# Layer-one attention logits of a GAT block: source scores spread through a DRAM table instead of transposed with the mask

### What is the reference?

```python
def gat_layer(x, mask, W, a_src, a_dst, bias, concat):
    xl = (x @ W).reshape(B, N, H, F)
    asrc = jnp.einsum('bnhf,hf->bnh', xl, a_src)
    adst = jnp.einsum('bnhf,hf->bnh', xl, a_dst)
    e = jax.nn.leaky_relu(asrc[:, :, None, :] + adst[:, None, :, :], NEG_SLOPE)
    e = jnp.where(mask[..., None], e, NEG_INF)
    attn = jax.nn.softmax(e, axis=1)
    out = jnp.einsum('bsdh,bshf->bdhf', attn, xl)
    ...
    return out + bias

mask = (adj > 0) | jnp.eye(N, dtype=bool)[None]
h = jax.nn.elu(gat_layer(x, mask, W1, att_src1, att_dst1, b1, concat=True))
h = gat_layer(h, mask, W2, att_src2, att_dst2, b2, concat=False)
return _layernorm(x + h, axis=-1)
```

### Which lines change?

The four source scores of each node are copied from PSUM to SBUF, written by a DMA to a table in DRAM (2 KB for a graph), and read back by a second DMA that gives every partition the whole table row of its graph. TensorE transposes the mask alone, one tile instead of four. VectorE adds the spread scores and the turned mask, and ScalarE's four leaky ReLUs read that sum from SBUF instead of PSUM, with the same bias. GpSimd's masked addition of layer two is written as tensor_tensor instead of tensor_scalar. The order within `step(t)` of every engine is new, the stages behind the scores lie one or two steps later, and the store comes at step 14 instead of 13.

```diff
-        masked1 = sb("masked1", [P, 2, H, P])
+        score_table = nc.dram_tensor("score_table", (B, P, H), F32, kind="Internal").ap()
+        score = sb("score", [P, 3, H])
+        score_rows = sb("score_rows", [P, 3, P, H])
+        logit1 = sb("logit1", [P, 2, H, P])
...
-        ps_z1 = psum("ps_z1", [P, H, P])
+        ps_mask = psum("ps_mask", [P, P])
...
-        FIRST, STEPS = -2, B + STORE
+        FIRST, STEPS = -3, B + STORE
...
+            def spread_scores(g):
+                sp.wait_ge(scores_done, g + 1)
+                sp.dma_start(score_table[g], score[:, g % 3]).then_inc(table_in, 16)
+                sp.wait_ge(table_in, 16 * (g + 1))
+                sp.dma_start(score_rows[:, g % 3].rearrange("p n h -> p (n h)"),
+                             score_table[g].rearrange("n h -> (n h)").partition_broadcast(P)).then_inc(rows_in[g % 3], 16)
...
             def mask_scores2(g):
                 pool.wait_ge(xl2_done, g + 1)
-                nc.gpsimd.tensor_scalar(masked2[:, g % 2], mask[:, g % MR], xl2[:, g % 3, DO:DO + 1], 0.0,
-                                        ALU.add, ALU.add).then_inc(masked2_done, 1)
+                nc.gpsimd.tensor_tensor(masked2[:, g % 2], mask[:, g % MR], xl2[:, g % 3, DO:DO + 1].broadcast_to([P, P]),
+                                        ALU.add).then_inc(masked2_done, 1)
...
             def leaky1(g):
+                act.wait_ge(logit1_done, g + 1)
                 act.wait_ge(xl_done, g + 1)
-                act.wait_ge(z1_made, g + 1)
                 for h in range(H):
                     target = HH * F + HH + h % HH
-                    last = nc.scalar.activation(lrelu1[:, g % 3, h], ps_z1[:, h, :], ACT.Prelu,
+                    last = nc.scalar.activation(lrelu1[:, g % 3, h], logit1[:, g % 2, h], ACT.Prelu,
                                                 bias=xl[:, g % LR, h // HH, target:target + 1], alpha=NEG_SLOPE)
...
-            def mask_scores1(g):
-                source = ps_xl[:, :, HH * F:HH * F + HH].unsqueeze(3).broadcast_to([P, HG, HH, P])
-                every_head = mask[:, g % MR].unsqueeze(1).unsqueeze(1).broadcast_to([P, HG, HH, P])
-                dve.wait_ge(mask_done, g + 1)
+            def scores(g):
                 dve.wait_ge(xl_made, g + 1)
-                nc.vector.tensor_tensor(masked1[:, g % 2].rearrange("p (j h) n -> p j h n", j=HG), source, every_head,
-                                        ALU.add).then_inc(masked1_done, 1)
+                nc.vector.tensor_copy(score[:, g % 3].rearrange("p (j h) -> p j h", j=HG),
+                                      ps_xl[:, :, HH * F:HH * F + HH]).then_inc(scores_done, 1)
+
+            def logits1(g):
+                dve.wait_ge(mask_turned, g + 1)
+                dve.wait_ge(rows_in[g % 3], 16 * (g // 3 + 1))
+                nc.vector.tensor_tensor(logit1[:, g % 2], score_rows[:, g % 3].rearrange("p n h -> p h n"),
+                                        ps_mask[:].unsqueeze(1).broadcast_to([P, H, P]), ALU.add).then_inc(logit1_done, 1)
...
-            def logits1(g):
-                after(pe, lrelu1_done, g)
-                pe.wait_ge(masked1_done, g + 1)
-                for h in range(H):
-                    last = nc.tensor.transpose(ps_z1[:, h, :], masked1[:, g % 2, h], ident[:])
-                last.then_inc(z1_made, 1)
+            def mask_transpose(g):
+                after(pe, logit1_done, g)
+                pe.wait_ge(mask_done, g + 1)
+                nc.tensor.transpose(ps_mask[:], mask[:, g % MR], ident[:]).then_inc(mask_turned, 1)
```

More of the change, by code:

```diff
@@ L43, in gat_block_program @@
     RR = 8
-    STORE = 13
+    STORE = 14
     MR = 12
@@ L147, in gat_block_program @@
         adj_in = [sem(f"adj_in{k}") for k in range(RING // PAIR)]
+        table_in = sem("table_in")
+        rows_in = [sem(f"rows_in{k}") for k in range(3)]
         y_out = [sem(f"y_out{k}") for k in range(2)]
         xl_made = sem("xl_made")
-        z1_made = sem("z1_made")
+        mask_turned = sem("mask_turned")
         pT_made = sem("pT_made")
@@ L169, in gat_block_program @@
         xl_done = sem("xl_done")
-        masked1_done = sem("masked1_done")
+        scores_done = sem("scores_done")
+        logit1_done = sem("logit1_done")
         max1_done = sem("max1_done")
@@ L219, in store @@
                 sp.dma_start(out[q], y_sb[:, slot * PAIR:slot * PAIR + PAIR, :]).then_inc(y_out[slot], 16)
+            def spread_scores(g):
[4 more added lines that the diff above has]
+                             score_table[g].rearrange("n h -> (n h)").partition_broadcast(P)).then_inc(rows_in[g % 3], 16)
             def step(t):
+                if live(t):
+                    spread_scores(t)
                 if t % PAIR == 0 and live(t + 3 * PAIR):
@@ L224, in step @@
                     load_adj(t // PAIR + 3)
-                if t % PAIR == 0 and live(t - 4):
-                    load_x((t - 4) // PAIR)
+                if t % PAIR == 0 and live(t - 6):
+                    load_x((t - 6) // PAIR)
                 if (t - STORE) % PAIR == PAIR - 1 and live(t - STORE):
@@ L285, in step @@
                     low_x(t + 1)
+                if (t - 11) % PAIR == PAIR - 1 and live(t - 11):
+                    deviations((t - 11) // PAIR)
+                if live(t - 8):
+                    mask_scores2(t - 8)
+                if live(t + 2):
+                    high_x(t + 2)
                 if live(t - 4):
                     normalise(t - 4)
[L288 to L291, removed]
                 if live(t - 6):
                     low_h(t - 6)
-                if 2 <= t < 2 + H:
+                if 1 <= t < 1 + H:
                     pool.wait_ge(w2_hi_ready, 1)
-                    low_w2(slice(t - 2, t - 1), slice(0, DO))
-                if t == 2 + H:
+                    low_w2(slice(t - 1, t), slice(0, DO))
+                if t == 1 + H:
                     pool.wait_ge(w2_hi_ready, 2)
                     low_w2(slice(0, H), slice(DO, W2C))
-                if live(t - 7):
-                    mask_scores2(t - 7)
             nc.gpsimd.memset(ones[:], 1.0).then_inc(consts_ready, 1)
@@ L372, in step @@
             def step(t):
+                if live(t - 5):
+                    attn1T_out(t - 5)
+                if live(t - 6):
+                    high_h(t - 6)
+                if live(t - 3):
+                    exp1_first(t - 3)
+                if live(t - 9):
+                    prob2T_out(t - 9)
+                if live(t - 8):
+                    leaky2(t - 8)
                 if live(t - 3):
@@ L376, in step @@
                     expu_out(t - 5)
+                if live(t - 2):
+                    leaky1(t - 2)
                 if live(t - 8):
                     exp2(t - 8)
[L379 to L391, removed]
+                if t == 0:
                     act.wait_ge(w2_in, 16 * 2)
                     nc.scalar.copy(w2_hi[:, :, 0:DO], w2[:, :, 0:DO]).then_inc(w2_hi_ready, 1)
-                if t == 5:
+                if t == 4:
                     act.wait_ge(w2_scores_ready, 2 * H)
@@ L507, in step @@
             def step(t):
+                if live(t - 3):
+                    max1(t - 3)
+                if live(t - 10):
+                    moments_begin(t - 10)
+                if live(t + 3):
+                    make_mask(t + 3)
+                if live(t - 10):
+                    moments_end(t - 10)
+                if live(t - 12):
+                    layer_norm(t - 12)
                 if t == 7:
@@ L511, in step @@
                     xl2_out(t - 7)
+                if live(t):
+                    scores(t)
+                    xl_out(t)
+                if t == 0:
+                    dve.wait_ge(w2_in, 16 * 2)
+                if 0 <= t < H:
+                    layer2_scores(t)
+                if live(t - 2):
+                    logits1(t - 2)
+                if live(t - 8):
+                    max2(t - 8)
                 if live(t - 9):
                     invert2(t - 9)
[L514 to L523, removed]
                 if live(t - 3):
@@ L527, in step @@
                     residual(t - 9)
+                if (t - 10) % PAIR == PAIR - 1 and live(t - 10):
+                    variances((t - 10) // PAIR)
                 if live(t - 5):
                     elu(t - 5)
[L530 to L541, removed]
             dve.wait_ge(consts_ready, 6)
@@ L655, in step @@
             def step(t):
+                if t == 7:
+                    layer2_column_sums()
                 if live(t - 6):
-                    product2_first(t - 6)
+                    combine1(t - 6)
+                if live(t - 5):
+                    attn1_transpose(t - 5)
+                if live(t - 10):
+                    combine2(t - 10)
+                if live(t - 7):
+                    product2_first(t - 7)
                 if live(t):
                     product1_first(t)
+                if live(t - 7):
```

(11 more changed lines are left out.)

### What does the profiler show before the change?

The page is one execution under the profiler, slowest core; times in us unless marked ns, Lnnn a source line. Parts: engine busy times, 40 slices in busy tenths (PEclk is TensorE's granted clock), DMA queues, the critical chain, the costliest instruction groups (busy, mean ns, idle before and its releaser), DMA issues.

```text
span 369.1 us, 9297 instructions
## 1 busy us (share of the span) xinstructions
PE 355.5 (96%) x2882; PEld 347.7 (94%) x2882; DVE 326.1 (88%) x890; ACT 329.7 (89%) x1221; POOL 325.5 (88%) x623
## 2 busy tenths in 40 slices
PE   7898999999999999999999999999999999999982
PEld 7788999999999999999999999999999999999871
DVE  3986789899999989999998999999898999989895
ACT  2498999999999999999999999999999999999951
POOL 3787999999999999999999999999999999977971
PEclk9899999999999999999999999999999999999996
DMA  7632212333222232332213333222133211111012
GB/s 259 226 115 75 71 30 74 99 102 101 78 87 57 83 101 99 101 102 73 73 67 93 102 99 101 98 75 70 65 99 101 72 59 59 49 40 55 33 59 85
DMA packets 19856, 32.19 MB, mean 87 GB/s; under 512 B 2272, under 2 KB 6880, under 8 KB 19808
## 3 DMA queue, kind: packets, MB, share of 16 engines
q1 hardware_dynamic: 19104, 30.42, 26.0%
q10 hardware_dynamic: 704, 1.18, 0.9%
HBM read 23.20 MB, written 8.39 MB: 86 GB/s over the span
## 4 chain that ended last, share of the span: by engine, by line
PE 86%; DVE 5%; ACT 2%; issue 2%; DMA 2%; POOL 1%; POOLq 0%; DVEq 0%; ACTq 0%
PE ps_xl L584 24%; PE ps_xl L609 23%; PE ps_u L632 14%; PE ps_pT L578 7%; PE ps_z L645 7%; PE ps_l L605 7%; PE ps_l L639 2%; PE ps_z L653 2%; DMA w<-in_W_dram 2%; DVE prod L422 1%; ACT prob L341 1%; ACT lrelu L335 1%; DVE masked L465 1%; DVE resid L504 1%; DVE xl L440 0%
## 5 line engine op out<-in xcount | busy, mean ns | idle before, releaser
L276 POOL TENSOR_TENSOR hT_lo<-hT,hT_hi 128x256 fp32r<-128x256 f32 x128 | 92.7, 744 | 15.6 <-ACT hT_hi L346 15.4
L341 ACT ACTIVATE prob<-lrelu,negmax 128x128 f32<-128x128 f32 x256 | 102.4, 415 | 1.5 <-DVE negmax L481 1.5
L263 POOL TENSOR_SCALAR attn<-prob,rden 128x128 f32<-128x128 f32 x256 | 90.8, 371 | 2.8 <-DVE rden L497 2.8
L335 ACT ACTIVATE lrelu<-ps_z,xl 128x128 f32<-128x128 f32 x256 | 73.2, 374 | 7.5 <-PE ps_z L645 5.9
L632 PE MATMUL ps_u<-attn1T,xl 128*128 128x128 f32 x512 | 67.8, 275 | 0.0
L632 PEld LDWEIGHTS ps_u<-attn1T,xl 128*128 128x128 f32 x512 | 62.2, 192 | 0.3 <-DVE hT L476 0.2
L268 POOL TENSOR_SCALAR masked<-mask,xl 128x128 f32<-128x128 f32 x64 | 50.1, 783 | 8.6 <-DVE xl L437 8.6
L609 PE MATMUL ps_xl<-w_hi,hT_hi 128*128 128x258 f32 x256 | 53.2, 330 | 1.0 <-DVE xl L437 1.0
L341 ACT ACTIVATION_READ_ACCUMULATOR prob<-lrelu,negmax 128x1 f32 x256 | 53.8, 210 | 0.0
L504 DVE SCALAR_TENSOR_TENSOR resid<-ps_l,rden,x_sb 128x256 f32<-128x256 f32 x64 | 31.0, 484 | 24.6 <-PE ps_l L605 24.4
L251 POOL TENSOR_TENSOR xT_lo<-xT_sb,xT_hi 128x256 fp32r<-128x256 f32 x64 | 47.2, 737 | 2.1 <-DVE w_lo L554 1.9
(11 more groups left out here) (67 smaller groups left out, 846.2 us busy)
## 6 DMA issues: line engine op xcount, KB each, us to landing
xT_sb<-in_xT_dram SPq DMA_DIRECT2D x32, 256.0 KB, 2.7
x_sb<-in_x_dram SPq DMA_DIRECT2D x32, 256.0 KB, 2.7
out_dram<-y_sb SPq DMA_DIRECT2D x32, 256.0 KB, 2.2
adj_sb<-in_adj_dram SPq DMA_DIRECT2D x32, 128.0 KB, 2.1
w1T<-in_W1T_dram SPq DMA_DIRECT2D x1, 512.0 KB, 4.0
w<-in_W_dram ACTq DMA_DIRECT2D x1, 512.0 KB, 5.6
w<-in_W_dram SPq DMA_DIRECT2D x1, 512.0 KB, 7.7
att_all<-in_att_b_dram ACTq DMA_DIRECT2D x1, 384.0 KB, 8.7
```

The source lines that it names most:

```text
L263: last = nc.gpsimd.tensor_scalar(attn1[:, g % 3, h], prob1[:, g % 2, h], rden1[:, g % 3, h:h + 1], 1.0, ALU.mult, ALU.mult)
L276: last = nc.gpsimd.tensor_tensor(hT_lo[:, g % 2, heads], hT[:, g % 2, heads], hT_hi[:, g % 2, heads].bitcast(F32), ALU.subtract)
L335: last = nc.scalar.activation(lrelu1[:, g % 3, h], ps_z1[:, h, :], ACT.Prelu, bias=xl[:, g % LR, h // HH, target:target + 1], alpha=NEG_SLOPE)
L341: return nc.scalar.activation(prob1[:, b, h], lrelu1[:, g % 3, h], ACT.Exp, bias=negmax1[:, b, h:h + 1], accum_out=den1[:, b, h:h + 1])
```

### How fast was the old version?

| what | value |
| --- | --- |
| median of 3 runs | 372.51 us (371.24 to 372.61) |
| profiled execution: its time, and its span | 371.33 us, 369.1 us |
| TensorE matmul busy | 355.5 us, 96% |
| ScalarE busy | 329.7 us, 89% |
| VectorE busy | 326.1 us, 88% |
| GpSimd busy | 325.5 us, 88% |
| mean granted TensorE clock | 0.987 |
| mean DMA traffic | 87 GB/s |

### What did the forecast say?

TensorE set the 5.3 us step; after the change ScalarE would, at 5.12 us. Saving 0.19 us a step, 12 us over 64 graphs, less about 2 us for a deeper pipeline, takes 372.5 to 362 us, range 355 to 371.

### Did it help?

Slower: a run takes 23.4% more time than it did.

The changed kernel takes 458.09 us (median of 4 runs, 456.73 to 462.71), the kernel before 371.88 us in the same comparison: ratio 1.234, 95% interval 1.2248 to 1.2432. The profiled execution has a span of 455.0 us, 85.9 more than before.

What follows compares the result with a forecast made beforehand.

Steps and rivals of the forecast that it cites:

- The two DMAs have almost two steps to land and should stay hidden.: Score table write and row read through DRAM: almost two steps to land, so no time was added for them.
- TensorE loses three transposes, and ScalarE becomes the limit at about 5.1 us a step.: TensorE's step: 0.33 us goes, leaving about 4.98 us; ScalarE keeps all its work at 5.09 us and limits.
- the 5.12 forecast: Whole step: 5.12 us with three engines close together, 0.19 less than before, 12 us over 64 graphs.
- the 0.2 us allowed for: ScalarE's four leaky ReLUs reading SBUF instead of PSUM: up to 0.2 us may come on top.
- of the same size: VectorE's masked addition, 662 ns, traded for one of the same size plus a small copy: 0.1 us more.
- The strongest other way that I named: VectorE's addition reading with a four-element stride at half rate: 0.6 us more, 5.5 us step, about 386 us; slower 0.13.
- forecast at 4.95 us a step: VectorE's work per step: about 4.84 us before, estimated 0.1 us more for the new addition and small copy.
- The pipeline is one step deeper ... about 2 us comes back.: Fill and drain: the span beyond 64 periods is 29.3 us over 13 steps, so one more step costs about 2 us.
- hardly gets worse: GpSimd's masked addition for layer two becomes another operation, with hardly any added cost; GpSimd was about 5.00 us a step.

Runs made afterwards that it cites:

- Two edits that start the first leaky ReLUs 4.3 us earlier: Mask made one step ahead instead of three, first logits added before layer two's score columns, against eight slots with the table write ahead of the loads: 367.26 us.

### Why was the prediction wrong?

The prediction was 362 us, and the kernel took 458.09 us against 371.88 us before. **The main cause is the order of issue in SyncE's one program.** The change made SyncE write each graph's scores to DRAM, wait until they had landed, read them back, and only then issue the loads and the store. It also issued the store one step later than before. The profile shows VectorE waiting 84.0 us for stores that were issued too late. With eight output slots instead of four and the table write issued ahead of the loads, and the same traffic, the kernel took 372.34 us.

- **"The two DMAs have almost two steps to land and should stay hidden."** This is the step that failed. I compared only when the rows land with when they are needed, and took SyncE's own wait for nothing. In the changed kernel VectorE waited only 0.6 us for rows. But behind the new wait in SyncE's program stands the store, and VectorE's layer norm can't write into an output slot before the store of that slot has landed. With the store put back one step alone the kernel took 411.70 us. With eight output slots instead of four, and nothing else changed, it took 402.64 us, so this wait alone was worth 55 us. Then VectorE waited 32.4 us for the rows, so they were not hidden either.
- **Large transfers ahead of a small write.** With eight slots SyncE itself was the slowest, 11.09 us for two graphs. Its 2 KB write took 4.2 us to land, and 1.6 us when the loads were left out; that kernel took 373.59 us. With all the traffic kept, but the rows read one step after the write, it landed in 1.4 us, and the kernel took 371.78 us. Issuing the write ahead of the loads, instead of behind them, brought 402.64 us down to 372.34 us; it landed in 2.9 us, and the loads were issued during the wait. The page "DMA: Bandwidth & Descriptors" of the Trainium skill, section "Queues, rings and completion order", says that each DMA engine takes the descriptors of one queue in the order of its ring. The landing times agree with that; no run here put the write on another queue.
- **TensorE loses three transposes, and ScalarE becomes the limit at about 5.1 us a step.** Right, once the waits were gone. With the rows read one step after the table is written, ScalarE's timeline repeats every 5.07 us (203.87 to 208.94) instead of TensorE's 5.30, near the 5.12 forecast, and ScalarE is busy 159.04 of 160 us. The four leaky ReLUs from SBUF took 1.17 us up to the next instruction instead of 1.00, within the 0.2 us allowed for.
- **VectorE's new addition "of the same size".** Wrong as a term: 1082 ns instead of 662. The strongest other way that I named, the step of four elements, did happen, with about 0.4 us rather than 0.6 (and its 4.95 and 0.6 make 5.55 us a step, by the same sum some 390 us and not 386). It wasn't what made the kernel slow: with this addition kept, eight slots and the order of issue gave 372.34 us. That VectorE, forecast at 4.95 us a step, didn't become the limit was luck. The addition and the small copy cost it 36.5 us more in all, yet its total grew by only 12.4: two untouched operations became shorter, the layer norm (557 to 422 ns) and the addition of epsilon to the variances (466 to 159 ns). No term had that. An estimate without it, 4.84 us and 36.5 us over 64 steps, is 5.4 us a step. The step of 16 bytes is what costs: laid out without it the addition took 679 ns. The page "SBUF — State Buffer" of the Trainium skill, section "Door 1: The DMA port swizzle", tells of 16-byte lines in SBUF and a penalty for each access that goes to a new line. The two durations agree with that, and here a step of exactly four fp32 elements was not free.
- **"The pipeline is one step deeper ... about 2 us comes back."** Mis-sized. With eight slots and the order of issue repaired, ScalarE gets its first leaky ReLU at 22.74 us instead of 12.11, about 10 us later: the first logits stand two steps behind the first scores, and the first masks wait for a later load. For the kernel that reads the rows one step after the write, ScalarE's account closes within 1 us: its idle time between 40 and 340 us fell from 12.6 to 1.1 us, which is 11.5 gained; it had done 8.6 us less work at 40 us (16.59 against 25.14), and it has 2.5 us more work in all (332.14 against 329.65). That leaves 0.4 us, and the kernel was measured at 371.78 us against 371.08, no difference. Two edits that start the first leaky ReLUs 4.3 us earlier brought 372.34 us down to 367.26.
- **GpSimd "hardly gets worse".** It got better, 783 to 400 ns, and it was off the path: made alone in the kernel before, this edit left the time at 371.69 us.

So the step came out as forecast, but the fill takes back what it gains. With the order of issue, the slots and the fill mended, and the addition reading the rows in their own order, it ran in 365.63 us, 1.6 per cent below the kernel before.

### What carries over to other kernels?

When a change adds a wait to a program that only issues transfers, list everything that stands behind that wait, and for each the engine that waits for its landing; compare the issue time of those, not only the landing of the new transfer. Put a small transfer that something waits for ahead of the large ones of the same queue, and do other issues between it and the wait. And price a longer way to the first result by the limiting engine's first instruction, not by a mean of filling and draining steps: on a balanced pipeline it can take back the whole gain of a shorter step.

### What did the runs show that was not expected?

- A write of 2 KB as 512 packets of 4 bytes, instead of 128 of 16, took so long that its rows were issued 10.8 us after it (200.82 to 211.60), and the kernel, with the store put back one step, took 830.56 us.
- A step of four fp32 elements costs VectorE about 400 ns in 512 elements, in reading (1082 to 1101 against 679 ns), and about the same when the writing has a step of 128 elements instead (1080 ns; with the same order of reading and consecutive writing it was 679). On ScalarE four leaky ReLUs of 128 elements that read with the step took 1.66 us instead of 1.17, and the kernel 25 us more.
- GpSimd's addition of a column to a 128x128 tile took 783 ns as tensor_scalar with two scalars and 400 ns as tensor_tensor with the column broadcast (469 ns in the kernel before). Its four normalisations, tensor_scalar too, took 371 ns each in the kernel before; why this one took twice as long was not tried. With this edit alone in the kernel before, VectorE's layer norm went from 557 to 438 ns, though its code was the same.
